# Attention and feed-forward on one core: a bank ring without skipped places, other transfer orders at both ends, and last results out of PSUM

**Profile.** One profiled execution on the slowest core, in us unless ns is written; L12 is line 12 of the kernel. 1 busy time (PEld: TensorE's weight loads), 2 busy tenths in 40 slices (PEclk: granted clock), 3 DMA queues, 4 the chain that ended last, 5 costly groups with the idle time before them and its releaser, 6 DMA issues. The chain is left out here.

```text
span 1643.1 us, 24698 instructions
## 1 busy us (share of the span) xinstructions
PE 1582.5 (96%) x8332; PEld 974.7 (59%) x8332; DVE 996.8 (61%) x1709; ACT 948.9 (58%) x1861; POOL 674.0 (41%) x696
## 2 busy tenths in 40 slices
PE   5899999999999999999998899999999999999997
PEld 3344444444444444444433588888888888888885
DVE  4788998889888988899887332323232323222232
ACT  2488778777878787877877543333343333333332
POOL 2454654565445545465425233423233332323221
PEclk7799999999999999999998899999999999999998
DMA  6556544564456445654548100201010010201010
GB/s 182 144 138 170 147 130 140 161 170 127 141 152 176 132 134 149 171 147 124 131 113 190 53 26 26 65 13 52 26 51 26 23 54 0 77 0 51 0 51 26
DMA packets 126824, 159.79 MB, mean 97 GB/s; under 512 B 39264, under 2 KB 64608, under 8 KB 126720
## 3 DMA queue, kind: packets, MB, share of 16 engines
q1 hardware_dynamic: 126720, 158.49, 34.6%
HBM read 94.14 MB, written 56.69 MB: 92 GB/s over the span
## 5 line engine op out<-in xcount | busy, mean ns | idle before, releaser
L646 DVE TENSOR_REDUCE neg_max<-ring 128x1 f32<-128x512 f32 x1024 | 648.2, 683 | 104.2 <-PE ring L842 103.8
L543 ACT ACTIVATE probs<-ring 128x512 f32<-128x512 f32 x1024 | 558.8, 594 | 182.7 <-PE ring L815 177.9
L986 POOL TENSOR_TENSOR ssq<-ssq,sq 128x512 f32<-128x512 f32 x120 | 167.9, 1399 | 447.3 <-ACT sq L1034 447.3
L1077 DVE TENSOR_TENSOR h<-up_ps,silu 128x512 f32<-128x512 f32 x128 | 88.5, 692 | 405.8 <-PE up_ps L1154 327.7
L852 PE MATMUL av_ps<-probs,vx 128*32 128x512 f32 x2048 | 278.4, 616 | 0.3 <-ACT probs L543 0.2
L1032 ACT ACTIVATE hh<-h 128x512 fp32r<-128x512 f32 x128 | 80.9, 632 | 250.3 <-DVE h L1077 250.3
L842 PE MATMUL ring<-qk_even 50*128 50x512 f32 x512 | 204.1, 478 | 16.6 <-DMA qk_even<-parts_d 9.6
L842 PE MATMUL ring<-qk_odd 50*128 50x512 f32 x512 | 202.7, 459 | 3.3 <-ACT probs L543 0.7
L1154 PE MATMUL gate_ps<-yh,wgu 128*128 128x512 f32 x512 | 199.8, 390 | 2.3 <-PEq L127 2.3
L1140 PE MATMUL out_ps<-wp,hh 128*128 128x512 f32 x512 | 200.1, 391 | 0.4 <-DVE hl L1081 0.4
L1154 PE MATMUL gate_ps<-yl,wgu 128*128 128x512 f32 x512 | 199.7, 390 | 0.0
(11 more groups left out here) (93 smaller groups left out, 2209.7 us busy)
## 6 DMA issues: line engine op xcount, KB each, us to landing
parts_d<-parts SPq DMA_DIRECT2D x120, 256.0 KB
qk_even<-parts_d SPq DMA_DIRECT2D x128, 128.0 KB
qk_odd<-parts_d SPq DMA_DIRECT2D x128, 128.0 KB
xs<-in_x_dram SPq DMA_DIRECT2D x16, 512.0 KB, 3.8
wf<-in_L_ffn_w_gate_up_dram SPq DMA_DIRECT2D x32, 256.0 KB, 2.9
qk_even<-parts_d SPq DMA_DIRECT2D x128, 64.0 KB
qk_odd<-parts_d SPq DMA_DIRECT2D x128, 64.0 KB
y_d<-y_s SPq DMA_DIRECT2D x16, 512.0 KB, 4.0
```

The lines of the kernel that those rows point to most:

```text
L543: act.activation(probs[:, k, 2 * half + odd, :], bank[:, :], ACT.Exp).then_inc(exp_done, 1)
L646: dve.tensor_reduce(out=neg_max[:, par, c:c + 1], in_=bank[:, :], axis=AX.X, op=ALU.max, negate=True).then_inc(max_done, 1)
L986: pool.tensor_tensor(ssq[:, par, :], ssq[:, par, :], sq[:, f % 2, :], ALU.add).then_inc(ssq_done, 1)
L1077: dve.tensor_tensor(h[:, f % 2, :], up_ps[f % 2][:, :], silu[:, f % 2, :], ALU.mult).then_inc(h_done, 1)
```

**Starting point.**

| what | value |
|---|---|
| measured, median of 3 runs | 1641.45 us (1640.27 to 1642.19) |
| profiled execution, its own time | 1645.24 us |
| profiled execution, span | 1643.1 us |
| TensorE busy, whole span | 1582.5 us (96%) |
| VectorE, ScalarE, GpSimd busy | 996.8, 948.9, 674.0 us |
| 400 to 800 us (attention): TensorE, VectorE, ScalarE busy | 395.64, 358.21, 317.25 of 400 us |
| 1200 to 1620 us (feed-forward): TensorE busy | 420.00 of 420 us |
| first maxima: split done, first load issued | 48.10 us, 55.34 us |
| last maxima: split done, first load issued | 894.96 us, 902.95 us |

**Reference program.**

```python
# x: (16, 256, 512); the mask: (16, 512)
Q, K, V = (proj(Wq), proj(Wk), proj(Wv))                # einsum('oc,bct->bto'), 16 heads
att = einsum('bhqd,bhkd->bhqk', Q, K) / sqrt(16) + b[0]
att = softmax(att * m + (1.0 - m) * -1e30)
y   = einsum('bhqk,bhkd->bhqd', att, V)                 # back to (16, 256, 512)
w_gate_up, w_proj = ternary_quant(...)                  # (4096, 512), (512, 2048), groups of 64
gate, up = split(einsum('bsd,hd->bsh', y, w_gate_up))
h  = silu(gate) * up
hn = h * rsqrt(mean(h * h, -1) + eps)                   # rms_norm over 2048
out = x + einsum('bsh,dh->bsd', hn, w_proj)
```

**Modification.** The ring takes every place in turn, over all batches; a use that does not occur takes none. In the first batch the load of the first maxima stands ahead of the third input's load and of the first projections' stores; two of these stores are issued by ScalarE; the fill of the shift rows for the second batch comes later. In the last batch most of the projection weights' transposing transfer comes at the start, and the later gate and up transposes stand behind the load of the last maxima. After the last feed-forward tile, VectorE adds the last squares, their sums go to another bank between the last matmuls, three results are scaled straight out of PSUM, the fourth goes through ScalarE and GpSimd, and four stores replace one. Left out below: `last_user` (now `BEFORE`), renamed calls, `BANK[batch, what]` in place of `BANK[what]` and the new names' declarations.

```diff
 TURN_UNIT = {turn: unit for unit, turn in TURNS.items()}
-SKIP_AFTER = (3, 5, 13, 15, 23)
-
-
-def ring_order():
-
-    order, place = [], 0
-    for unit in range(NG * UNITS):
-        taken = [("mx", unit, 0), ("sc", unit, 1), ("sc", unit, 0), ("mx", unit, 1)]
-        if unit in TURNS:
-            taken.append(("turn", *TURNS[unit]))
-        for what in taken:
-            order.append((what, place % RING))
-            place += 1
-        place += unit in SKIP_AFTER
-    assert place % RING == 0
-    return order
-
-
-ORDER = ring_order()
-BANK = dict(ORDER)
-
 
 def happens(batch, what):
...
+def place_banks():
+
+    holder, bank_of, before = [None] * RING, {}, {}
+    for batch in range(NB + 1):
+        for unit in range(NG * UNITS):
+            uses = [("mx", unit, 0), ("sc", unit, 1), ("sc", unit, 0), ("mx", unit, 1)]
+            if unit in TURNS:
+                uses.append(("turn", *TURNS[unit]))
+            for what in uses:
+                if not happens(batch, what):
+                    continue
+                place = len(bank_of) % RING
+                bank_of[batch, what], before[batch, what] = place, holder[place]
+                holder[place] = batch, what
+    return bank_of, before
+
+
+BANK, BEFORE = place_banks()
 
 
...
+
+        def store_parts(queue, batch, par, i):
+
+            wait(queue, qk_split, 4 * batch + i - 3)
+            for part in range(2):
+                queue.dma_start(parts_d[par, i // 2, HP * (i % 2):HP * (i % 2) + HP, DH * part:DH * part + DH, :],
+                                parts[:, i % 2, part, :].bitcast(F32)).then_inc(parts_out[i % 2], 16)
 
         block = ctx.enter_context(nc.Block())
 
...
                 load_side(0, 0, g)
                 load_side(0, 1, g)
-            load_shift(1)
 
             def body(batch, half, par, first, last):
                 group = 4 * batch
                 if not first:
                     load_max(group - 1, 1 - par, NG - 1)
-                if not isinstance(batch, int) or batch + 2 < NB:
+                if last:
+                    sp.wait_ge(w_out, 16 * CHUNKS * (batch - 1))
+                    sp.wait_ge(v_ready, 2 * NB)
+                    sp.wait_ge(k_copied, 2 * NB)
+                    turn_proj(0, D - 4 * NB)
+                if first:
+                    load_max(0, 0, 0)
+                if batch + 2 < NB:
                     wait(sp, v_ready, 2 * batch + 2, sp_passed)
                     wait(sp, x_split, CT * batch + 2 * CT, sp_passed)
                     load_x(batch + 2, par)
                 for _, (kind, i) in sorted(TURNS.items()):
-                    if kind == "qk" and not last:
-                        store_parts(batch + 1, 1 - par, i)
-                    elif kind == "max" and i in (0, 1):
+                    if kind == "qk" and not last and (i >= 2 or not first):
+                        store_parts(sp, batch + 1, 1 - par, i)
+                    elif kind == "max" and (i == 1 or i == 0 and not first):
                         load_max(group + i, par, i)
+                if first:
+                    load_shift(1)
                 if not last:
 
                     for i in range(2):
...
@@ -386,17 +377,11 @@
                 else:
 
                     sp.wait_ge(scored, 2 * UNITS * group)
-                    sp.wait_ge(w_out, 16 * CHUNKS * batch)
                     sp.wait_ge(y_out, 16 * (batch - 1))
                     load_y(sp, y_d, shared, 0)
                     turn_gate(0, EARLY)
-                    turn_up(0, EARLY)
                 load_max(group + 2, par, 2)
-                if last:
-                    turn_gate(EARLY, FT)
-                    turn_up(EARLY, FT - 2)
-                    turn_proj(0, D - 2 * NB)
-                else:
+                if not last:
                     wait(sp, w_cast, 3 * CHUNKS * (batch + 1), sp_passed)
                     load_w(batch + 1)
                     load_qkx(batch + 1, 1 - par, 2)
@@ -404,6 +389,8 @@
                 if not first:
                     wait(sp, y_done, 4 * batch, sp_passed)
                     sp.dma_start(y_d[batch - 1].rearrange("(k p) c -> p k c", p=P), y_s[:, :, :]).then_inc(y_out, 16)
+                if last:
+                    turn_up(0, EARLY)
                 wait(sp, w_quant, CHUNKS * batch + CHUNKS, sp_passed)
                 for c in range(2):
                     sp.dma_start(wgu_d.rearrange("(n c p) d -> n c p d", c=2, p=P)[batch, c], wq2[:, c, :]).then_inc(w_out, 16)
@@ -411,9 +398,11 @@
 
             bodies(body)
             load_max(4 * NB - 1, 1, NG - 1)
+            turn_gate(EARLY, FT)
+            turn_up(EARLY, FT - 2)
             sp.wait_ge(w_out, 16 * CHUNKS * NB)
             turn_up(FT - 2, FT)
-            turn_proj(D - 2 * NB, D)
+            turn_proj(D - 4 * NB, D)
             sp.wait_ge(y_done, 4 * NB)
             sp.dma_start(y_d[NB - 1].rearrange("(k p) c -> p k c", p=P), y_s[:, :, :]).then_inc(y_out, 16)
 
...
                         if i < 2:
-                            copy_q(batch + 1, i, bank_of(kind, i))
+                            copy_q(batch + 1, i, bank_of(batch, kind, i))
+                    if batch == 0 and unit - 3 in turns and turns[unit - 3] in (("qk", 0), ("qk", 1)):
+                        store_parts(act, 1, 1, turns[unit - 3][1])
                     if kind == "v":
-                        copy_v(batch + 1, 1 - par, i, bank_of(kind, i))
...
             load_x(PAIRS - 1)
-            store(PAIRS - 1)
-            sp.wait_ge(res_out, 16 * PAIRS)
+            for i in (1, 2, 3, 0):
+                sp.wait_ge(last_done[i], 1)
+                sp.dma_start(out.rearrange("(n a) (k p) d -> n p (a k) d", a=2, p=P)[PAIRS - 1, :, i, :], res[:, i, :]).then_inc(res_out, 16)
+            sp.wait_ge(res_out, 16 * PAIRS + 48)
 
         @block.gpsimd
         def _(pool):
...
             inverse(PAIRS - 1)
+            pool.wait_ge(last_raw, 1)
+            pool.tensor_tensor(res[:, 3, :], raw[:, 3, :], xt[:, 3, :], ALU.add).then_inc(last_done[3], 1)
...
-            copy_raw(PAIRS - 1)
+            act.wait_ge(inv_done, PAIRS)
+            act.wait_ge(last_used, 3)
+            act.wait_ge(res_done, 4 * PAIRS)
+            act.wait_ge(res_out, 16 * (PAIRS - 1))
+            act.wait_ge(x_in, 16 * PAIRS)
+            act.activation(raw[:, 3, :], out_ps[3][:, :], ACT.Copy, scale=inv[:, 1, 3:4]).then_inc(last_raw, 1)
 
         @block.vector
         def _(dve):
...
             body(PAIRS - 1, 1)
-            inverse(PAIRS - 1)
-            for i in range(4):
-                finish(PAIRS - 1, i)
+            dve.wait_ge(sq_done, FT * PAIRS)
+            dve.wait_ge(ssq_done, FT * PAIRS - 1)
+            dve.tensor_tensor(ssq[:, 1, :], ssq[:, 1, :], sq[:, (FT - 1) % 2, :], ALU.add).then_inc(ssq_done, 1)
+            inverse(PAIRS - 1, gate_ps[0])
+            dve.wait_ge(inv_done, PAIRS)
+            dve.wait_ge(x_in, 16 * PAIRS)
+            dve.wait_ge(res_out, 16 * (PAIRS - 1))
+            for i, used in ((1, 1), (2, 2), (0, 4)):
+                dve.wait_ge(last_used, used)
+                dve.scalar_tensor_tensor(out=res[:, i, :], in0=out_ps[i][:, :], scalar=inv[:, 1, i:i + 1], in1=xt[:, i, :],
+                                         op0=ALU.mult, op1=ALU.add).then_inc(last_done[i], 1)
 
         @block.tensor
         def _(pe):
-            def sum_squares(n, par):
+            def sum_squares(n, par, sums=out_ps[0]):
                 pe.wait_ge(ones_done, 2)
                 wait(pe, ssq_done, FT * n + FT)
-                wait(pe, raw_done, 4 * n + 4)
+                if sums is out_ps[0]:
+                    wait(pe, raw_done, 4 * n + 4)
                 for i in range(4):
-                    last = pe.matmul(out_ps[0][:, i:i + 1], ssq[:, par, P * i:P * i + P], ones[:, :], start=True, stop=True)
+                    last = pe.matmul(sums[:, i:i + 1], ssq[:, par, P * i:P * i + P], ones[:, :], start=True, stop=True)
...
             body(PAIRS - 1, 1)
-            project(PAIRS - 1, FT - 1)
-            sum_squares(PAIRS - 1, 1)
+            pe.wait_ge(hl_done, FT * PAIRS)
+            for i in (1, 2, 3, 0):
+                if i == 3:
+                    sum_squares(PAIRS - 1, 1, gate_ps[0])
+                for part in (hh, hl):
+                    last = pe.matmul(out_ps[i][:, :], part[:, (FT - 1) % 2, P * i:P * i + P], wp[:, FT - 1, :],
+                                     start=False, stop=part is hl)
+                last.then_inc(last_used, 1)
 
```

More of the change, by code:

```diff
@@ L63 @@
 TURN_UNIT = {turn: unit for unit, turn in TURNS.items()}
-SKIP_AFTER = (3, 5, 13, 15, 23)
-def ring_order():
-    order, place = [], 0
-    for unit in range(NG * UNITS):
-        taken = [("mx", unit, 0), ("sc", unit, 1), ("sc", unit, 0), ("mx", unit, 1)]
-        if unit in TURNS:
-            taken.append(("turn", *TURNS[unit]))
-        for what in taken:
-            order.append((what, place % RING))
-            place += 1
-        place += unit in SKIP_AFTER
```

(51 more changed lines are left out.)

**Outcome.** New time over old: 0.9819, so faster.

| | median | runs |
|---|---|---|
| before | 1641.72 us | 1640.27 to 1642.19, 4 runs |
| after | 1612.23 us | 1609.68 to 1613.14, 4 runs |

The ratio is 0.9819, with a 95% interval of 0.9802 to 0.9836: 29.5 us less. The profiled execution of after took 1609.68 us (span 1607.8 us), that of before 1645.24 us (span 1643.1 us), so the two traces differ by 35.3 us, some 6 us more than the medians. The profiled execution of after is the fastest of its kernel, and that of before is slower than all four of its timed runs, so terms read from the two traces come out large.

What follows compares the result with a forecast made beforehand. In attention TensorE sets the pace with little slack on VectorE; at the ends it waits for transfers or a serial chain. Ring 7 + first maxima 3.8 + last maxima 4.5 + end 5.5 = 20.8 us less: 1620.7 us, range 1611 to 1630.

Steps and rivals of the forecast that it cites:

- the term of the end: Kernel end: overlapped sums, three scalings and earlier stores save 4 us, a smaller last store about 1.5 us: 5.5 us.
- The ring's term: Attention batches: TensorE's gaps for VectorE near the empty places shrink 0.3 to 0.6 us in each of 15 batches: 7 us.
- First maxima: Start of attention: loaded at once, they land before TensorE asks for them, taking out the wait of 3.8 us.
- Last maxima: End of attention: with big transposes behind their load, the 5.0 us wait goes, perhaps less some 0.5 us: 4.5 us.
- The other side: Attention: TensorE waits about 2 us more per batch for projection banks, costing 30 us: about 1657 us; slower: 0.03.

**Why the prediction was right, and where its sum was wrong.**

**The outcome.** The kernel went from 1641.7 to 1612.2 us, 29.5 us less. 20.8 us less was forecast, with a range that held the time by 1.2 us. The direction was right, and so were the term of the end and that of the first maxima when taken on the old ring. The ring's term was wrong in size and place, and its two errors were of opposite sign: too much in the steady batches, far too little in the last one. That helped the sum to stay in the range.

**The main cause.** The gain sits at the two ends of the attention part. There about half of the ring's uses do not occur, and the old ring left their places empty besides its five regular ones, so that TensorE waited for banks and, in the last batch, ran at the lower clock for a time; and there the loads of the maxima were issued late. The last batch and the two steps behind it took 83.57 us before and 67.05 us after, 16.5 of the 35.3 us by which the two profiled executions differ; the start up to the second batch's output store won 8.1 us, the end of the kernel 6.4 us, the thirteen batches between only 2.7 us. With the ring of before put back alone the kernel took 1627.7 us; with the last batch's transfers put back alone 1622.6 us; with the first batch's 1622.0 us. Against the 1612.2 us of the whole change these cost 15.5, 10.3 and 9.8 us. Together with the 6.4 us of the end that is 42 us, more than the 29.5 us won, so the parts lean on each other.

**First maxima: "the wait of 3.8 us is taken out".** In size right for this part taken on the old ring: the start took 147.86 us before and 143.98 us with everything but the ring changed, 3.9 us less. The step that failed is that the wait goes: with the ring it is 4.6 us. The ring brings TensorE to that point about 8 us earlier (at 49.3 us, against 57.1 us with the ring of before). The load is issued at 47.87 us, although the maxima are split at 42.7 us, since the queue is still busy issuing others. With the new ring and the old order of transfers TensorE waited 10.55 us, and the start took 148.2 us as before. A wait is not a cap on what an earlier load can bring, once something else makes the waiting engine faster.

**The ring: "an estimate of 7 us, 0.3 to 0.6 us in each of 15 batches".** This was the term with the wrong size and shape. In the thirteen middle batches the gain was 2.7 us, 0.2 us each. The forecast counted about ten gaps for VectorE in a batch, some 3 to 4 us, and held that most would stay because VectorE is behind. The view of waits ahead of the weight loads has 17 of them in a batch, 8.4 us. Its largest lines over the thirteen batches, before and then after (total, times, longest):

```profile
PEld ring L842 <- ACT probs L543: 113.4, 156, 0.8
PEld ring L842 <- DVE neg_max L646: 80.9, 143, 0.8
```

```profile
PEld ring L833 <- ACT probs L532: 171.0, 247, 0.8
PEld ring L833 <- DVE neg_max L637: 28.1, 65, 0.5
```

Over all lines of this view the gaps that end with VectorE fell from 108.9 to 47.8 us, and those that end with ScalarE rose from 170.2 to 228.2 us. So more than half of the gaps for VectorE did hang on the empty places, the two that were shown (0.47 and 0.22 us) not among them; but ScalarE's reads were the next limit, and took over nearly all that was won. With the new ring alone on the kernel before the view is as in after, and with the five empty places kept as in before.

What was overlooked is the other half of the edit: in the first two steps only maxima use the ring, in the last two only exponentials, and the last batch has no projections for a next one; the places of these absent uses had stayed empty. With the absent uses dropped but the five empty places kept, the kernel took 1618.7 us, against 1627.7 us with the whole old ring, and the last stretch fell from 76.07 to 69.50 us. So absent uses are worth about 9 us and the empty places 4 to 6 us. That the ring's gain hangs on the loads is shown by the ring alone on the old kernel: 7.6 us, half of what it brings in company.

**Last maxima: "the wait of 5.0 us goes, perhaps less some 0.5 us".** It fell to 0.3 us, as forecast. On the old ring the moved transfers shortened the last stretch by 7.5 us (83.57 to 76.07) where 4.5 were forecast. The other 9.0 us there (76.07 to 67.05) are the ring's, and no term of the forecast had them. The granted clock has a large part in both. In the trace of before it was 0.50 (1.2 GHz instead of 2.4) in several stretches, 845 to 848 us and 900 to 905 us among them, and a group of eight matmuls that takes 1.06 us at the full clock took 1.72 and 1.93 us there. In the trace of after it was 1.00 from 830 us until the last matmuls. An estimate of what the lower clock cost is TensorE's busy time times the missing share of the clock, for instance 9.19 times 0.31, or 2.8 us, from 840 to 850 us. Summed over the last stretch in steps of one microsecond:

| kernel | last stretch | wait for the last maxima | lower clock, estimate |
|---|---|---|---|
| before | 83.57 us | 5.0 us | 9 us |
| before, with the new ring alone | 78.16 us | 10.3 us | 2 us |
| whole change, but the ring of before | 76.07 us | none seen | 7 us |
| whole change, but the five empty places kept | 69.50 us | 0.4 us | 3 us |
| whole change, but the last batch's transfers as before | 78.84 us | 10.4 us | 3 us |
| whole change | 67.05 us | 0.3 us | 0 us |

So of the 16.5 us some 9 are the lower clock and 4.7 the wait. The two came apart: with the ring of before and no such wait the clock still fell twice, behind waits under 1 us for VectorE and ScalarE, and with the new ring and a wait of 10.3 us it was low only during and behind that wait. With the gate and up transposes alone put back ahead of the load of the last maxima, TensorE waited 5.5 us, the granted clock was 0.71 and 0.78 in the two stretches of ten microseconds from 880 us on, and the kernel took about 5 us more. With all of the last batch's order put back it waited 10.4 us and lost 10.3 us. In the timed runs these two losses are no larger than the waits; in the traces they are 8.0 and 11.8 us.

The low clock at 845 us stood behind waits of only 0.3 and 0.5 us for VectorE and ScalarE:

```profile
842.04 0.50 PE L815 MATMUL ring<-qk_even 52*128 52x512 f32 x2 [0.31 <-DVE neg_max L646]
843.04 0.50 PE L842 MATMUL ring<-qk_odd 50*128 50x512 f32 x1 [0.50 <-ACT probs L543]
843.47 1.72 PE L852 MATMUL av_ps<-probs,vx 128*32 128x512 f32 x8
```

The Trainium skill, on the page "TensorE: Matmul & The Clock Gate" under "A second HAM failure mode: psum-queue depth-cycling", tells of a kernel whose turns through PSUM banks leave TensorE idle so often for a moment that its clock alternates between the two levels. By that, this trace agrees: the clock fell in a stretch in which no wait was longer than 0.5 us.

**The end: "5.5 us".** 6.4 us in the profiles, all of it from the last `h` tile on. This stretch is the same 10.7 us in all six kernels that have the new end, against 16.3 and 17.1 us in the two that have the old one. These two differ by the clock. The sums took 1.84 us in the trace of before at a granted clock of 0.50, and 1.02 us with the ring alone changed, behind the same wait of 2.25 us but at 1.00. So the new end itself wins 5.6 us (16.34 less 10.69), almost what was forecast, and the rest of the 6.4 us is the clock. The forecast took the 1.84 us over for the new sums, which needed 0.95 us; the rest of the chain came one step behind the other, as it had it. The 1.5 us that it gave to the smaller last store stood on no row: in the trace of before 4.7 us passed from the issue of the one store to the end of the span, and after 2.8 us from the issue of the last of four.

**Feed-forward: nothing was forecast.** It took 701.3 us before and 699.7 us after. Both values come back in the other kernels (699.7 us in four of the eight, 701.3 us in the other four). The four longer ones have a granted clock of 0.83 over its first ten microseconds, the four shorter ones 1.00. In a stretch in which TensorE is busy throughout, that is 1.7 us by the estimate above, against the 1.6 us measured. It goes with the clock at the start of the feed-forward and not with one part of the change: among the longer ones are the kernel with the first batch's transfers put back and that with the five empty places kept.

**The other side.** The slower case, projection banks that hold TensorE up without the empty places, did not come: the middle batches are faster without them.

**What to carry to other kernels.**

When resources are handed out by a fixed pattern, look first at the stretches where part of the pattern does not occur: there the places of absent uses stand empty, and that was worth more here than the spots in the steady stretch that the eye goes to. A gap ahead of an engine shows that it waited, not that the next limit is far away: here 61 us of gaps for VectorE went in thirteen batches, 58 us of gaps for ScalarE came in their place, and 2.7 us were won. Where two parts of a change feed the same point, price them together: a faster engine only lengthens the wait for a late load, and an earlier load then brings more than the wait that the old trace shows. And read the granted clock beside the waits: some 9 of the 16.5 us won in the last stretch were the clock, which a list of waits does not show.

**What the runs showed of the hardware.**

Small waits cost more than their length, because the granted clock of TensorE can fall behind them: a wait of 1.99 us at 95.62 us in one of the kernels was followed by a stretch at 0.56, and waits of 0.3 and 0.5 us in the kernel before by one at 0.50. In the kernel with the ring of before put back, two pairs of waits under 1 us each had the clock fall behind them. Not every wait did that: in the same kernel, waits of 0.80 and 0.93 us near 84 and 98 us were followed by stretches at 1.00. Eight matmuls with one column each took 1.84 us at a granted clock of 0.50, and 1.02 us at 1.00, both behind an idle stretch of 2.25 us; in the middle of other matmuls at 1.00 they took 0.95 us. A feed-forward that began at a granted clock of 0.83 over ten microseconds took 1.6 us longer than one at 1.00, in four kernels against four.
